# Attention products of a graph layer in high and low parts, with the element-wise work around them reordered

## The diff under test

Each fp32 attention product becomes three fp32r products: high weights by high values, high weights by low values, low weights by high values. A high part is a copy in fp32r, a low part the difference to it. `hh` is split as it is taken from PSUM (ScalarE the high part, VectorE the low one). `probs` is split per tile of output rows, two tiles ahead: ScalarE copies the high part of 11 x 128 columns to a ring of two places, VectorE writes the low part. The product of the second branch with its gate moves from VectorE to ScalarE, the sigmoid comes one tile behind, the residual two tiles behind. The square root of a group's norm and its application stand apart in ScalarE's order; the first group's application comes in iteration 7, behind the copy for tile 9. The transposes that TensorE makes after product 7 (`if it == 7: turn_rows(2, 0)`) stay where they are. TensorE's products that make `hh` use other banks and wait for `hh_split`. Some small buffers move; these parts are left out below.

```diff
@@ -122,14 +122,17 @@
         h1 = wide[:, 0:NT * D].rearrange("p (t n) -> p t n", n=D)
-        hh1 = wide[:, NT * (D + 2):NT * (2 * D + 3)].rearrange("p (t n) -> p t n", n=D + 1)
+        mixed = h1
+        hh_high = wide_parts[:, NT * (D + 2):2 * NT * (D + 2)].rearrange("p (t n) -> p t n", n=D + 2)
+        hh_low = y_parts[:].rearrange("p (t n) -> p t n", t=NT)
+        attn_ring = gT_parts[:].rearrange("p (s t n) -> p s t n", s=2, t=NT)
         w_hh, w_xb = wb2[:, :, 0:D + 3], wb2[:, :, D + 3:2 * D + 5]
         fb = wide[:, 0:NT * 2 * D].rearrange("p (t n) -> p t n", n=2 * D)
         x3 = wide[:, 0:NT * D].rearrange("p (t n) -> p t n", n=D)
         scratch = xres[:].rearrange("p t n -> p (t n)")
         masked = scratch[:, 0:N]
         dumps = (masked, scratch[:, N:2 * N], gT[:, 0:N])
-        w1T = gT[0:A, N:N + C * P].rearrange("p (c n) -> p c n", c=C)
+        w1T = cand[0:A, 0:4, :].rearrange("p t n -> p (t n)").rearrange("p (c n) -> p c n", c=C)
         order = scratch[:, N + N // 2:2 * N].bitcast(BF16)
...
@@ -333,6 +341,7 @@
         SX_BANKS = (1, 6, 2, 3, 4, 5)
+        HH_BANKS = (2, 3, 2, 3, 2, 3, 1, 2, 3, 1, 2)
         V3_BANKS = (0, 1, 2, 3, 5, 6, 0, 1, 2, 3, 5)
...
@@ -584,11 +594,15 @@
                 for t in tiles:
-                    r, b = rows(t), 2 + t % 2
+                    r, b = rows(t), HH_BANKS[t]
                     if t < 2:
                         pe.wait_ge(l0_taken, 8)
-                    else:
-                        pe.wait_ge(hh_taken, t - 1)
+                    elif t == 4:
+                        pe.wait_ge(hh_split, 3)
+                    elif t == 5:
+                        pe.wait_ge(hh_split, 4)
+                    elif t >= 7 or t < 4:
+                        pe.wait_ge(hh_split, t - 2 if t >= 7 else t - 1)
                     product(bank(b, r, D + 3), [(hT[:, c, t * P:t * P + r], w_hh[:, c, :]) for c in range(C)]
...
@@ -654,13 +669,24 @@
                         ).then_inc(xb_made, 1)
-            pe.wait_ge(hh_taken, NT)
+            pe.wait_ge(hh_split, NT)
             pe.wait_ge(ones_set, 1)
-            pe.wait_ge(attn_ready, NT)
             for it in range(NT):
+                r = rows(it)
                 if it >= 4:
                     pe.wait_ge(mix_ready, it - 3)
-                product(bank(it % 4, rows(it), D + 1), adj_pairs(it, hh1, lhs=probs, n=D + 1)).then_inc(xa_made, 1)
+                pe.wait_ge(attn_high_ready, it + 1)
+                for jt in range(NT):
+                    q = rows(jt)
+                    weights = attn_ring[0:q, it % 2, jt, 0:r]
+                    pe.matmul(bank(it % 4, r, D + 2), weights, hh_high[0:q, jt, :], start=(jt == 0), stop=False)
+                    pe.matmul(bank(it % 4, r, D), weights, hh_low[0:q, jt, :], start=False, stop=False)
+                pe.wait_ge(attn_low_ready, it + 1)
+                for jt in range(NT):
+                    q = rows(jt)
+                    ins = pe.matmul(bank(it % 4, r, D + 2), attn_low[0:q, jt, it * P:it * P + r], hh_high[0:q, jt, :],
+                                    start=False, stop=(jt == NT - 1))
+                ins.then_inc(xa_made, 1)
                 if it == 1:
...
@@ -984,8 +1010,8 @@
                     act.wait_ge(hh_made, t + 1)
-                    ch.link(nc.scalar.copy(hh1[0:r, t, 0:D], ps[0:r, 2 + t % 2, 0:D]))
-                    ch.tell(nc.scalar.copy(gpre[0:r, t, :], ps[0:r, 2 + t % 2, D:D + 3]), hh_taken)
+                    ch.link(nc.scalar.copy(hh_high[0:r, t, 0:D], ps[0:r, HH_BANKS[t], 0:D]))
+                    ch.tell(nc.scalar.copy(gpre[0:r, t, :], ps[0:r, HH_BANKS[t], D:D + 3]), hh_taken)
 
...
@@ -998,25 +1024,58 @@
             for t in range(NT):
-                r = rows(t)
-                ch.tell(nc.scalar.activation(probs[0:r, t, :], left[0:r, :], ACT.Identity,
-                                             bias=gpre[0:r, t, 2:3]), score_ready)
+                ch.tell(nc.scalar.activation(probs[:, t, :], left, ACT.Identity, bias=gpre[:, t, 2:3]),
+                        score_ready)
             for t in range(NT):
-                r = rows(t)
                 act.wait_ge(leaky_ready, t + 1)
-                ch.tell(nc.scalar.activation(probs[0:r, t, :], probs[0:r, t, :], ACT.Exp, scale=-1.0), exp1_ready)
+                ch.tell(nc.scalar.activation(probs[:, t, :], probs[:, t, :], ACT.Exp, scale=-1.0), exp1_ready)
+
+            def attn_high(it):
+
+                r = rows(it)
+                if it == 0:
+                    act.wait_ge(attn_ready, NT)
+                if it >= 2:
+                    act.wait_ge(xa_made, it - 1)
+                ch.tell(nc.scalar.copy(attn_ring[:, it % 2, :, 0:r], probs[:, :, it * P:it * P + r]), attn_high_ready)
+
             for k, (s, n) in enumerate(SLICES):
+                if k == 2:
+                    attn_high(0)
                 for c in range(C):
                     act.wait_ge(sums_made, 2 * k + c + 1)
                     ch.tell(nc.scalar.copy(hT[:, c, s:s + n], ps[:, (0, 4, 6)[k] + c, 0:n]), sums_taken)
+            attn_high(1)
             act.wait_ge(gates_pre, 1)
             ch.tell(nc.scalar.activation(gates[:], gates[:], ACT.Sigmoid), gates_ready)
-            for g, group in enumerate(GROUPS):
-                for t in group:
-                    r = rows(t)
-                    act.wait_ge(mix_ready, t + 1)
-                    ch.tell(nc.scalar.activation(y[0:r, t, :], y[0:r, t, :], ACT.Sigmoid), sig_ready)
-                norm_rows(g, h, xres, ACT.Relu, h_ready)
+            act.wait_ge(gates_ready, 1)
+
+            def gate(t):
+
+                r = rows(t)
+                ch.tell(nc.scalar.activation(mixed[0:r, t, :], mixed[0:r, t, :], ACT.Copy, scale=gates[0:r, t, 1:2]), gated)
+
+            def squash(t):
+
+                r = rows(t)
+                act.wait_ge(mix_ready, t + 1)
+                ch.tell(nc.scalar.activation(mixed[0:r, t, :], mixed[0:r, t, :], ACT.Sigmoid), sig_ready)
+
+            gate(0)
+            gate(1)
+            for t in range(NT):
+                if t + 2 < NT:
+                    attn_high(t + 2)
+                    gate(t + 2)
+                if t in (5, 9):
+                    norm_root(t // 4 - 1)
+                if t >= 1:
+                    squash(t - 1)
+                if t == 7:
+                    norm_apply(0, h, xres, ACT.Relu, h_ready)
+            squash(NT - 1)
+            norm_apply(1, h, xres, ACT.Relu, h_ready)
+            norm_rows(2, h, xres, ACT.Relu, h_ready)
 
...
@@ -1284,6 +1342,14 @@
 
+            def hh_lower(tiles):
+
+                for t in tiles:
+                    r = rows(t)
+                    dve.wait_ge(hh_taken, t + 1)
+                    ch.tell(V.tensor_tensor(hh_low[0:r, t, :], ps[0:r, HH_BANKS[t], 0:D], hh_high[0:r, t, 0:D],
+                                            ALU.subtract), hh_split)
+
             less_sums(0)
...
@@ -1301,9 +1367,12 @@
             less_sums(2)
+            hh_lower(GROUPS[0])
             layer0_out(2)
             take_turned(1, 1)
+            hh_lower(GROUPS[1])
             take_turned(1, 2)
+            hh_lower(GROUPS[2])
 
...
@@ -1324,12 +1393,24 @@
                                                ALU.not_equal, ALU.mult), attn_ready)
+
+            def lower_attn(it):
+
+                r = rows(it)
+                cut = (slice(0, P), slice(0, NT), slice(it * P, it * P + r))
+                dve.wait_ge(attn_high_ready, it + 1)
+                ch.tell(V.tensor_tensor(attn_low[cut], probs[cut], attn_ring[:, it % 2, :, 0:r], ALU.subtract),
+                        attn_low_ready)
+
+            lower_attn(0)
             for t in range(NT):
                 r = rows(t)
                 dve.wait_ge(xb_made, t + 1)
-                ch.link(V.tensor_tensor(y[0:r, t, :], ps[0:r, 4 + t % 4, 0:D], rowv[0:r, 1, :], ALU.add))
+                ch.link(V.tensor_tensor(mixed[0:r, t, :], ps[0:r, 4 + t % 4, 0:D], rowv[0:r, 1, :], ALU.add))
                 ch.tell(V.tensor_tensor(gates[0:r, t, :], ps[0:r, 4 + t % 4, D:D + 2], gpre[0:r, t, 0:2], ALU.add),
                         xb_taken)
+                if t == 0:
+                    lower_attn(1)
             ch.link(V.tensor_scalar(gates[:, :, 0], gates[:, :, 0], cols[:, 8:9], None, ALU.add))
...
@@ -1341,17 +1422,17 @@
                 ch.link(V.tensor_tensor(ratio, ratio, gates[0:r, t, 0:1], ALU.mult))
-                ch.link(V.tensor_scalar(y[0:r, t, :], y[0:r, t, :], gates[0:r, t, 1:2], None, ALU.mult))
-                ch.tell(V.scalar_tensor_tensor(y[0:r, t, :], ps[0:r, t % 4, 0:D], ratio, y[0:r, t, :],
+                dve.wait_ge(gated, t + 1)
+                ch.tell(V.scalar_tensor_tensor(mixed[0:r, t, :], ps[0:r, t % 4, 0:D], ratio, mixed[0:r, t, :],
                                                ALU.mult, ALU.add), mix_ready)
 
             def residual(t):
                 r = rows(t)
                 dve.wait_ge(sig_ready, t + 1)
```

(37 more changed lines are left out.)

## The program it belongs to

```python
h = jnp.maximum(_layernorm(x), 0.0)
# layer 1
attn_a = sigmoid(concatenate([adj @ h, h], 1) @ Wa.T + ba)      # one gate per row
attn_b = sigmoid(concatenate([adj @ h, h], 1) @ Wb.T + bb)
hh = h @ W_sa
scores = (hh @ a_sa[0, :D])[:, None] + (hh @ a_sa[0, D:])[None, :]
e = where(adj != 0, exp(-leaky_relu(scores, 0.01)), 0.0)
attn = e / (sum(e, axis=1, keepdims=True) + 1e-05)
x = x + sigmoid(attn_a * (attn @ hh) + attn_b * (adj @ (h @ W_gcnb) + b_gcnb))
```

## Baseline

| | |
|---|---|
| time, median of 3 runs | 759.22 us (757.42 to 759.74) |
| the profiled execution | 757.83 us, span 756.0 us |
| PE busy | 675.2 us (89%) |
| DVE busy | 548.3 us (73%) |
| ACT busy | 362.8 us (48%) |
| POOL busy | 61.6 us (8%) |
| mean granted TensorE clock | 0.966 of full speed |
| chain of waits, by engine | PE 47%, DVE 41%, ACT 6%, issue 4% |
| attention products | 171.7 to about 226.3 us of the span |

### Profiler output for the unedited kernel

One profiled execution on the slowest core, in us unless ns is written; L12 is line 12 of the kernel. 1 busy time (PEld: TensorE's weight loads), 2 busy tenths in 40 slices (PEclk: granted clock), 3 DMA queues, 4 the chain that ended last, 5 costly groups with the idle time before them and its releaser, 6 DMA issues.

```text
span 756.0 us, 8546 instructions
## 1 busy us (share of the span) xinstructions
PE 675.2 (89%) x2865; PEld 451.5 (60%) x2865; DVE 548.3 (73%) x1328; ACT 362.8 (48%) x608; POOL 61.6 (8%) x73
## 2 busy tenths in 40 slices
PE   2999999999997688999889999999998069898897
PEld 2755764478883445997554444444443058687797
DVE  6423436944455789762789999999999879988862
ACT  4382137911333653452687988883000825456200
POOL 1300000003117000000000000000000044220000
PEclk9999999999998999999999999999999569899999
DMA  8510010001000000000000010000000020000001
GB/s 321 199 20 0 1 28 1 0 0 36 22 29 18 0 1 1 2 1 1 0 1 0 0 43 0 1 0 0 2 0 14 0 75 1 0 1 0 1 29 47
DMA packets 13981, 16.98 MB, mean 22 GB/s; under 512 B 3963, under 2 KB 12579, under 8 KB 13933
## 3 DMA queue, kind: packets, MB, share of 16 engines
q1 hardware_dynamic: 13244, 16.00, 6.3%
q10 hardware_dynamic: 688, 0.39, 0.2%
HBM read 13.62 MB, written 2.77 MB: 22 GB/s over the span
## 4 chain that ended last, share of the span: by engine, by line
PE 47%; DVE 41%; ACT 6%; issue 4%; POOL 2%; DMA 1%; DVEq 0%; ACTq 0%; POOLq 0%
PE ps L502 35%; DVE xres L1429 13%; PE ps L871 4%; DVE cand L1599 3%; PE ps L716 2%; DVE probs L1400 2%; PE ps L878 2%; PE ps L540 2%; DVE cand L1390 2%; DVE gT L1610 2%; DVE xres L1724 2%; DVE xres L1594 1%; PE ps L628 1%; DVE xres L1717 1%; POOL probs L491 1%
## 5 line engine op out<-in xcount | busy, mean ns | idle before, releaser
L502 PE MATMUL ps<-wide,adjT 128*128 128x512 f32 (+3 forms) x242 | 105.7, 592 | 0.0
L502 PE MATMUL ps<-adjT,h 128*128 128x512 f32 (+3 forms) x264 | 101.4, 542 | 1.8 <-DVE probs L1400 1.8
L1429 DVE SCALAR_TENSOR_TENSOR xres<-probs,stat 128x1354 f32<-128x1354 f32 x65 | 101.4, 1626 | 0.0
L502 PEld LDWEIGHTS ps<-wide,adjT 128*128 128x128 f32 (+3 forms) x242 | 45.0, 186 | 58.9 <-issue 58.9
L502 PEld LDWEIGHTS ps<-adjT,h 128*128 128x128 f32 (+1 forms) x264 | 49.4, 189 | 49.8 <-issue 40.4
L502 PE MATMUL ps<-h,gT 128*128 128x257 f32 (+3 forms) x242 | 57.4, 394 | 0.0
L502 PE MATMUL ps<-wide,probs 128*128 128x257 f32 (+3 forms) x242 | 53.4, 380 | 0.0
L1057 ACT ACTIVATE waste<-probs,stat 128x1354 bf16<-128x1354 f32 (+2 forms) x34 | 45.1, 1326 | 15.4 <-DVE stat L1425 14.5
L502 PEld LDWEIGHTS ps<-h,gT 128*128 128x128 f32 (+3 forms) x242 | 46.3, 195 | 8.0
L502 PEld LDWEIGHTS ps<-wide,probs 128*128 128x128 f32 (+3 forms) x242 | 44.6, 185 | 7.8
L502 PE MATMUL ps<-wb,hT 128*128 128x256 f32 (+5 forms) x176 | 42.0, 394 | 3.6 <-ACT hT L948 2.8
(11 more groups left out here) (293 smaller groups left out, 1222.4 us busy)
## 6 DMA issues: line engine op xcount, KB each, us to landing
probs<-in_adj SPq DMA_DIRECT2D x10, 677.0 KB, 14.6
wb<-in_L_gnn_U SPq DMA_DIRECT2D x6, 256.0 KB, 3.1
x_rows<-y SPq DMA_DIRECT2D x10, 128.0 KB
wide<-x_rows SPq DMA_DIRECT2D x1, 1280.0 KB
out_rows<-xres SPq DMA_DIRECT2D x10, 128.0 KB
xres<-in_x SPq DMA_DIRECT2D x2, 512.0 KB, 5.3
probs<-in_adj SPq DMA_DIRECT2D x1, 391.4 KB
wb<-in_L_gnn_weight ACTq DMA_DIRECT2D x1, 256.0 KB, 4.1
```

The source lines that it names most:

```text
L502: last = pe.matmul(dst, lhsT, rhs, start=(k == 0), stop=(k == len(pairs) - 1))
L1429: c.lag(V.scalar_tensor_tensor(dumps[t % 2], probs[:, t, :], limit[:, t:t + 1], probs[:, t, :], ALU.is_ge, ALU.mult, accum_out=S["mass"][: ...
```

## Measured

Run time stayed within half a per cent, up by 0.45%.

| | before | after |
|---|---|---|
| time, median of 5 runs | 759.22 us (757.42 to 759.74) | 762.18 us (761.78 to 763.55) |
| the profiled execution, and its span | 757.83 us, 756.0 us | 762.18 us, 760.1 us |
| PE busy | 675.2 us | 665.5 us |
| DVE busy | 548.3 us | 566.3 us |
| ACT busy | 362.8 us | 383.0 us |

The ratio is 1.0045, with a 95% interval of 1.0029 to 1.0061: the changed kernel is 3 us slower. The forecast was no change, 758.5 us.

What follows compares the result with a forecast made beforehand. The prediction took TensorE to set the time where the change acts. Its terms, -10 + 5 + 2.5 + 1 + 1 us, were called close to zero: 759.2 - 0.7 = 758.5 us, between 753.5 and 762.5.

Steps and rivals of the forecast that it cites:

- Saving of the products: Attention products on TensorE: a tile takes 3.9 us instead of 4.85 us, removing about 10 us over 11 tiles.
- The pause: Behind product 7: TensorE stands through ScalarE's copy, a gate product, a sigmoid and four norm applications, about 5 us.
- The clock: After the pause behind product 7: TensorE's clock falls from full to 0.50, costing 2 to 3 us more.
- The splitting of the values ahead: Ahead of the attention sums: splitting the values adds about 1 us by slower bank turnover.
- The tail: End of the attention stage: the residual two tiles behind lengthens the tail by about 1 us.
- strongest way to a slower end: VectorE, as full as TensorE, falls behind; low parts come late, 0.3 us a tile, giving about 762 us.

Runs made afterwards that it cites:

- the old order of the element-wise work: The changed kernel, products still in parts, with gate product, sigmoid, residual and norm ordered as in the kernel before: 764.32 us, ratio 1.0073 to the kernel before.

## Review

### Why the forecast of no change was wrong

The forecast was a sum near zero: 10 us saved by the products, 5 us given back by a pause behind product 7, 2.5 us by the clock after it, 1 us each at the start and in the tail. (These add to 0.5 us saved; the forecast took 0.7.) The kernel became 3.0 us slower (762.18 against 759.22 us, ratio 1.0045, interval 1.0029 to 1.0061).

The step that failed is the size of the sum's terms, the saving first: it was put at 10 us and is 9.0. The loss in the tail was put at 1 us and is 1.8, and a wait of 0.6 us was left out.

The main cause of the outcome was foreseen, and is shown. The change lets ScalarE apply the norm of the first group of rows only behind its high-part copy for tile 9, which waits for product 7, while TensorE still wants to transpose that group right behind product 7. TensorE stands 5.7 us, its clock falls from 1.00 to 0.50, and the two cost 8.0 of the 9.0 us that the cheaper products save; losses of some 3 us at the start, in tile 3 and in the tail then make the kernel slower. With the transposes and VectorE's copy of them moved two tiles later, and nothing else, the kernel took 753.8 us, 8.4 us less than the changed kernel and 0.63% less than the one before (ratio 0.9937, 0.9916 to 0.9958). In the profiled executions this took 7.0 us out of layer 1. With the pause kept but filled with unused matmuls the kernel took 759.1 us; product 8 was then done 2.3 us earlier, which is the share of the clock. Applying the norm ahead of the copy for tile 9 was not tried.

Step by step, up to the moment when VectorE copies the third group of transposed rows (241.40 us before, 243.73 after, 2.3 us later):

- Saving of the products, forecast 10 us, measured 9.0. This is the term that was mis-sized most. The forecast divided 53.4 us of busy time by 11 tiles and took 4.85 us as a tile's time. VectorE's first operations on the first two products start at 176.78 and 181.53 us in the kernel before, so a tile is 4.75 us; after, it is 3.93 us, where 3.9 was forecast. 11 x 0.82 = 9.0 us.
- The pause, forecast 5, measured 5.7. ScalarE was late for the copy by some 0.7 us: the root of the norm had waited 0.85 us for VectorE's statistics, and the root and the sigmoid behind it each loaded a table, 1.28 us a time. The Trainium skill, page "ScalarE: Activation LUTs", section "What ACT_TABLE_LOAD costs", gives 1283 ns for the load and about 1380 ns of drain with it. The trace agrees on the load; no drain is seen here, as the root ended at 202.53 and the sigmoid began at 203.84 us. The measurement decides.
- The clock, forecast 2.5, measured 2.3: the transposes took 1.97 us where they take 1.09 at full clock, and product 8 was late by the rest. The granted clock was 0.50 of full speed from about 210 to 216 us, after 5.7 us of standing. The Trainium skill, page "TensorE: Matmul & The Clock Gate", section "HAM oscillation — how this bites in real kernels", tells of a kernel in which each burst of matmuls starts at half the clock again after the wait before it. The trace agrees in this pause and in the one of the tail.
- The splitting of the values ahead, forecast 1, measured 0.7: the first attention product began at 172.4 instead of 171.7 us.
- Not forecast: 0.6 us of TensorE waiting for VectorE's copy of the turned weights in tile 3, which now stands behind a 1.67 us subtraction.
- The tail, forecast 1, measured 1.8: TensorE was free at 226.8 instead of 226.25 us, and the third group's copy came 16.9 instead of 15.15 us after that. It stood 7.0 us for the second group's norm and went on at half clock. The table load for the root of that norm began at 226.1 us, where before it began at 219.6, and VectorE ended the norm's statistics only at 231.0 us, where before it ended them at 221.7, as they now stand behind its work on product 10 and on the residual of tile 8. With that pause filled with unused matmuls, the stretch ended 1.8 us earlier and the kernel took 760.0 us, ratio 0.9999 to the kernel before timed beside it.
- The measured terms add up to -9.0 + 5.7 + 2.3 + 0.7 + 0.6 + 1.8 = +2.1 us, beside the 2.3 us that the stretch is longer. Each step of the mechanism was there but one small wait; most of the errors in size went the same way, and in a sum of large terms that nearly cancel this turned a small gain into a loss.
- What was named as the strongest way to a slower end, VectorE falling behind with the low parts, did not happen: TensorE never waited for a low part, and without the pause the tiles still came every 3.93 to 4.08 us. That the time named for it, 762 us, was met is chance.

A part lies outside layer 1. The later layers' code is the same but for one wait that moved from ScalarE to GpSimd, and in the profiled pair they add 1.6 us to those 2.3: from VectorE's copy of the third group to its first operation on the rows of the last result it is 489.4 us before and 491.0 us after. Windows of 6 us of TensorE, first of the kernel before and then of the kernel after (stretch, length, busy, clock, DMA), show that the clock falls behind another pause:

```profile
655.00:661.00 6.00, 3.77 (x15) 0.62 0.00 0
661.00:667.00 6.00, 5.38 (x20) 0.81 0.00 0
667.00:673.00 6.00, 5.72 (x32) 1.00 0.01 3
```

```profile
655.00:661.00 6.00, 2.89 (x20) 1.00 0.00 1
661.00:667.00 6.00, 3.59 (x17) 1.00 0.00 0
667.00:673.00 6.00, 4.57 (x17) 0.52 0.00 0
```

The profiled executions with the transposes later, with the pause filled and with the tail filled had it in the earlier place (489.1 to 489.3 us for the same stretch), the one with the old order of the element-wise work in the later (491.9 us). All four have the moved wait and three of them the earlier place, so the wait alone does not explain it. Whether the change moves the place, or it differs from execution to execution, stays open; no run was made for it. A difference of this size does occur between executions of one kernel: 14 of the kernel before, timed beside the experiments, ranged from 757.25 to 760.58 us. So the gains of whole executions given above, 8.4 us and about 3 us, are less certain than what the traces show in layer 1. By the medians, 3.0 us less the 2.3 us of layer 1, the part outside is about 0.7 us.

### What to carry to other kernels

When an engine's work is delayed by a tile or two to fill a pipeline, list who takes its results and where in their own order they ask for them: here the transposes, `if it == 7`, had to move with the norm and did not, and it cost 8.4 us by the medians, 7.0 us of them in layer 1. A pause of TensorE has two prices, the pause and the half clock behind it; the second can be read off by filling the pause with unused matmuls, at the work right behind it rather than from the whole time. In a sum of large terms that nearly cancel, take each tile's time from the starts of successive tiles and not from busy time over a count.

### What the runs showed of the hardware

Unused work can pay: 40 fp32r products of 256 columns in a pause of 5.7 us kept the clock at 1.00 and brought the next product 2.3 us forward; the kernel took 759.1 against 762.2 us. Of 52 such products in a pause of 7.0 us 1.8 us were seen in the same layer, and the kernel's ratio to before was 0.9999 against 1.0045. In both, some 1.7 to 1.9 us of the profiled difference lay in later layers and is not explained by the filling. Three fp32r matmuls of 258, 256 and 258 columns cost a tile of eleven 3.93 us, against 4.75 us for the one fp32 product of 257 columns that they replace, so the split saved 17% here. ScalarE's fp32r copy of 128 x 1408 took 1.37 us and VectorE's subtraction of the same size mostly 1.62 to 1.67 us.
